# One block of programs for routing and experts, four tiles fetched ahead, and the last batch by halves

### What is the reference?

```python
x = _layernorm(x + _L0_attn_ref(x, ...))   # gated scan over the tokens, then an MLP
# _L0_ffn_ref, on the result x:
abel_out = gelu(xn @ abel_w + abel_b)
topw, topi = top_k(xn @ moe_gate_w + moe_gate_b, 2)      # 2 of 8 experts
h = gelu(einsum('bsd,edh->ebsh', xn, ew1) + eb1)
eo = einsum('ebsh,ehd->ebsd', h, ew2) + eb2
moe_out = einsum('ebsd,bse->bsd', eo, w_dense)
for i in range(3): moe_out = moe_out @ expm(gens[i])
gate = sigmoid(concat([abel_out, moe_out]) @ gc_w + gc_b)
mixed = abel_out * (1 - gate) + moe_out * gate
return _layernorm(x + (x_res + mixed))                   # x_res is the input x
```

### What was edited?

Both parts write into one block, and the clearing and the barrier behind the first part are gone. 41 semaphores that are done with early are allocated ahead, cleared by GpSimd in batch 5 and used again in the second part. Four tiles are fetched in the first part in place of two; two of them are transposed there, as before. At the end every difference and gate is computed by half batches, the last batch's variances are shared between ScalarE and VectorE, and its output is stored tile by tile from two queues.

```diff
-FETCHED = 2
+FETCHED, TURNED = 4, 2
+CLEARED = 5
@@ phase_a
         def sem(name):
-            used.append(ctx.enter_context(nc.semaphore(name)))
-            return used[-1]
+            if name in EARLY:
+                return kept["early"][EARLY.index(name)]
+            return kept["keep"].enter_context(nc.semaphore(name))
-        block = ctx.enter_context(nc.Block())
+        block = kept["block"]
...
+                if i == CLEARED:
+                    nc.gpsimd.sem_clear(range(kept["early"][0].num, kept["early"][-1].num + 1))
...
-            for n in range(FETCHED):
+            for n in range(TURNED):
                 dve.wait_ge(zs_in[n], 64)
                 turn_rows(nc, xt[:, n], xb[:, n], xT_done)
...
-    numbers = sorted(s.num for s in used)
-    nc.gpsimd.sem_clear(range(numbers[0], numbers[-1] + 1))
-    nc.all_engine_barrier()
@@ experts, sync
-                if not (isinstance(q, int) and q < FETCHED):
-                    row = sp.value_load(...)
-                    wait(sp, xT_done, q - 3)
-                    fetch_rows(sp, zs_dram, row, xb[:, k % 4], zs_in[k % 4])
-                if not isinstance(q, int):
-                    load_tags(q, k)
-                elif q >= FETCHED:
-                    if q < 2 * FETCHED:
-                        load_tags(q - FETCHED, k - FETCHED)
-                    load_tags(q, k)
-                    if q == GROUP - 1:
+                if isinstance(q, int) and q < FETCHED:
+                    load_tags(q, k)
+                    if q == FETCHED - 1:
                         for s in ab_stored:
                             sp.wait_ge(s, 16 * BATCHES // 2)
                         sp.wait_ge(abx_stored, 16 * BATCHES)
+                    return
+                row = sp.value_load(...)
+                wait(sp, xT_done, q - 3)
+                fetch_rows(sp, zs_dram, row, xb[:, k % 4], zs_in[k % 4])
+                load_tags(q, k)
...
+                if b == LAST:
+                    wait(sp, res_v, finished_by_vector(b))
+                    for n in vector_tiles(b):
+                        sp.dma_start(rows_of(out, b)[:, n], got[:, b, 0, n, 0:D]).then_inc(out_stored, 16)
+                    return
...
+            sp.wait_ge(xe_tail, 1)
             over_tiles(sp, load, every_four=load_branch)
@@ experts, scalar
-                act.wait_ge(diff_r, differences(b))
-                nc.scalar.activation(gate[:, b], diff[:, b % 2, :, D], ACT.Sigmoid, bias=gc_b[:, :])
+                for h in range(2):
+                    at = slice(h * TT // 2, (h + 1) * TT // 2)
+                    act.wait_ge(diff_r, 2 * b + h + 1)
+                    nc.scalar.activation(gate[:, b, at], diff[:, b % 2, at, D], ACT.Sigmoid, bias=gc_b[:, :])
...
-                for n in range(TT):
+                for n in range(TT if b < LAST else TT // 2):      # squares
...
+            for n in act_tiles(LAST):
+                wait(act, res_r, finished_by_act(LAST - 1) + n + 1)
+                act.dma_start(rows_of(out, LAST)[:, n], got[:, LAST, 0, n, 0:D]).then_inc(out_stored, 16)
@@ experts, vector
                 else:
-                    dve.wait_ge(sum_r, summed(b))
-                    nc.vector.tensor_tensor(diff[:, b % 2], banks[...], abel[:, b], ALU.subtract)
+                    for h in range(2):
+                        at = slice(h * TT // 2, (h + 1) * TT // 2)
+                        dve.wait_ge(sum_r, summed(b) - TT // 2 * (1 - h))
+                        nc.vector.tensor_tensor(diff[:, b % 2, at], banks[...], abel[:, b, at], ALU.subtract)
...
+            def last_spreads():
+                for n in range(TT // 2, TT):
+                    nc.vector.bn_stats(st_c[:, n - TT // 2], mix[:, LAST % MIX, n]).then_inc(st_r, 1)
+                dve.wait_ge(st_r, TT // 2)
+                for n in range(TT // 2, TT):
+                    nc.vector.bn_aggr(mv_c[:, n - TT // 2], st_c[:, n - TT // 2]).then_inc(mv_r, 1)
+                dve.wait_ge(mv_r, TT // 2)
+                wait(dve, rs_r, LAST - 1)
+                nc.vector.tensor_scalar(ve[:, LAST % 2, TT // 2:TT], mv_c[:, :, 1], 1.0, EPS, ALU.mult, ALU.add)
@@ experts, tensor
-                if b > 2:
-                    pe.wait_ge(diff_r, differences(b - 2))
                 pe.wait_ge(got_in[b], 32)
                 for n in range(added_by_vector(b), TT):
+                    if b > 2 and n % (TT // 2) == 0:
+                        pe.wait_ge(diff_r, 2 * (b - 2) + n // (TT // 2) + 1)
```

More of the change, by code:

```diff
@@ L97 @@
 CY2 = (857 - 58 * R177) / 630
+EARLY = ("gens_in0", "gens_in1", "gens_in2", "thr_r", "norm_r", "all_norm", "sq_r", "mat_r", "turned", "aT_r", "prod_done",
+         "coef_r", "rhs_r", "pair_turned", "pair_r", "pair_done", "turnmat_r", "late_turned", "late_copied", "late_done",
+         "late_r", "fill_r", "zs_filled", "vec_in", "w_head", "w_tail", "mean_done", "ident_done", "tok_in", "tok_head",
+         "tok_r", "bias_done", "bias_set", "const_r", "late_in", "plus_one", "turn_r", "eb_done", "w_in_even", "w_in_odd")
+CLEARED = 5
 def phase_a(nc, t, kept, scratch, added):
@@ L113, in pb @@
             return ctx.enter_context(nc.psum_tensor(name, shape, dt))
-        used = []
         def sem(name):
-            used.append(ctx.enter_context(nc.semaphore(name)))
-            return used[-1]
+            if name in EARLY:
+                return kept["early"][EARLY.index(name)]
+            return kept["keep"].enter_context(nc.semaphore(name))
         taken = [0]
@@ L1825, in moe @@
         xe = tile_f[:, 2 * FC * SLOT:2 * (FC + KC) * SLOT].rearrange("p (b k n) -> p b k n", b=2, k=KC)
+        early = [keep.enter_context(nc.semaphore(n)) for n in EARLY]
+        block = keep.enter_context(nc.Block())
         phase_a(nc, t, locals(), scratch, added)
@@ L1846, in pb @@
             return ctx.enter_context(nc.psum_tensor(name, shape, dt))
+        early = list(kept["early"])
         def sem(name):
-            return ctx.enter_context(nc.semaphore(name))
+            return early.pop(0) if early else ctx.enter_context(nc.semaphore(name))
+        LAST = BATCHES - 1
         GROUP, RING = 4, 8
@@ L1887, in experts @@
             "both_r", "diff_r", "gate_r", "mix_r", "mean_r", "spread_r", "ve_r", "rs_r", "shift_r", "res_r")]
-        block = ctx.enter_context(nc.Block())
+        st_r, mv_r = sem("c_st_r"), sem("c_mv_r")
+        st_c, mv_c = sb("st_c", [P, TT // 2, 6]), sb("mv_c", [P, TT // 2, 2])
+        block = kept["block"]
         def added_by_vector(b):
@@ L1897, in differences @@
         def differences(b):
-            return sum(2 if k < 3 else 1 for k in range(b + 1))
+            return 2 * (b + 1)
         def act_tiles(b):
@@ L1953, in load @@
             def load(q, k):
-                if not (isinstance(q, int) and q < FETCHED):
-                    row = sp.value_load(tile_row[0:1, bass.ds(q, 1)], min_val=0, max_val=NE * REGION - SLOT)
-                    wait(sp, xT_done, q - 3)
-                    fetch_rows(sp, zs_dram, row, xb[:, k % 4], zs_in[k % 4])
-                if not isinstance(q, int):
-                    load_tags(q, k)
-                elif q >= FETCHED:
-                    if q < 2 * FETCHED:
-                        load_tags(q - FETCHED, k - FETCHED)
-                    load_tags(q, k)
-                    if q == GROUP - 1:
+                if isinstance(q, int) and q < FETCHED:
+                    load_tags(q, k)
+                    if q == FETCHED - 1:
                         for s in ab_stored:
@@ L1968, in load @@
                         sp.wait_ge(abx_stored, 16 * BATCHES)
+                    return
+                row = sp.value_load(tile_row[0:1, bass.ds(q, 1)], min_val=0, max_val=NE * REGION - SLOT)
+                wait(sp, xT_done, q - 3)
+                fetch_rows(sp, zs_dram, row, xb[:, k % 4], zs_in[k % 4])
+                load_tags(q, k)
             def load_tags(q, k):
@@ L2005, in _ @@
                 store(b)
-            sp.wait_ge(out_stored, 16 * BATCHES)
+            sp.wait_ge(out_stored, 16 * (BATCHES - 1 + TT))
         @block.gpsimd
@@ L2022, in rstd @@
             def rstd(b):
-                pool.wait_ge(ve_r, b + 1)
+                pool.wait_ge(ve_r, b + 1 if b < LAST else b + 2)
                 wait_finished(pool, b - 2)
@@ L2079, in gates_of @@
             def gates_of(b):
-                act.wait_ge(diff_r, differences(b))
-                nc.scalar.activation(gate[:, b], diff[:, b % 2, :, D], ACT.Sigmoid, bias=gc_b[:, :])\
-                    .then_inc(gate_r, 1)
+                for h in range(2):
+                    at = slice(h * TT // 2, (h + 1) * TT // 2)
+                    act.wait_ge(diff_r, 2 * b + h + 1)
+                    nc.scalar.activation(gate[:, b, at], diff[:, b % 2, at, D], ACT.Sigmoid, bias=gc_b[:, :])\
+                        .then_inc(gate_r, 1)
             def spreads(b):
@@ L2113, in _ @@
                     finished(b - 1)
-            finished(BATCHES - 1)
+            finished(LAST)
```

(31 more changed lines are left out.)

### Where does the old version spend its time?

One profiled execution on the slowest core, in us unless ns is written; L12 is line 12 of the kernel. 1 busy time (PEld: TensorE's weight loads), 2 busy tenths in 40 slices (PEclk: granted clock), 3 DMA queues, 4 the chain that ended last, 5 costly groups with the idle time before them and its releaser, 6 DMA issues. The chain is left out here.

```text
span 713.0 us, 16663 instructions
## 1 busy us (share of the span) xinstructions
PE 671.1 (94%) x4747; PEld 509.3 (71%) x4748; DVE 580.4 (81%) x1538; ACT 457.4 (64%) x859; POOL 246.9 (35%) x307
## 2 busy tenths in 40 slices
PE   8899999999999999999999988899999999999890
PEld 8767657566575756658575876688888888887780
DVE  4989768899899999989899887578777877775584
ACT  4246484865849476584947454678778778785175
POOL 2112030033608163360806452134344343343153
PEclk9999999999999999999999999999999999999996
DMA  5653214156553736455764754366666645510794
GB/s 150 196 157 59 89 26 94 60 90 221 111 142 101 155 116 110 157 110 133 250 128 145 232 180 127 64 167 163 163 165 166 160 119 139 150 45 19 243 319 148
DMA packets 124567, 99.22 MB, mean 139 GB/s; under 512 B 60496, under 2 KB 114651, under 8 KB 124380
## 3 DMA queue, kind: packets, MB, share of 16 engines
q1 hardware_dynamic: 108092, 68.82, 33.9%
q0 software_dynamic: 16416, 29.67, 17.7%
HBM read 62.42 MB, written 33.68 MB: 135 GB/s over the span
## 5 line engine op out<-in xcount | busy, mean ns | idle before, releaser
L2016 POOL DMA_INDIRECT scratch_ys<-ye,place x78 | 80.6, 1033 | 148.5 <-ACT ye L2069 112.6
L79 PE MATMUL bank<-words 128*128 128x512 bf16 (+1 forms) x576 | 109.4, 343 | 3.9 <-DVE logits L1103 3.2
L79 PE MATMUL banks<-shared,words 128*128 128x256 bf16 x936 | 108.5, 273 | 4.3 <-PEq L1794 2.5
L79 PE MATMUL banks<-words,shared 128*128 x936 | 110.4, 274 | 1.9 <-DVE yb L2158 0.7
L79 PEld LDWEIGHTS banks<-shared,words 128*128 x936 | 91.2, 98 | 16.2 <-issue 5.5
L79 PEld LDWEIGHTS banks<-words,shared 128*128 128x128 bf16 x936 | 90.5, 98 | 16.7 <-issue 4.4
L79 PEld LDWEIGHTS bank<-words 128*128 128x128 bf16 x576 | 55.6, 98 | 50.3 <-issue 6.6
L79 PE MATMUL bank<-xn_s,mlp_w 128*128 128x512 bf16 x384 | 87.0, 379 | 0.5 <-DVE xn_s L820 0.5
L79 PE MATMUL bank<-mlp_w,shared 128*128 128x256 bf16 x768 | 86.5, 273 | 0.0
L79 PEld LDWEIGHTS bank<-mlp_w,shared 128*128 128x128 bf16 x768 | 75.0, 98 | 10.5 <-issue 0.4
L525 POOL DMA_INDIRECT scratch_zs<-rows,pos x64 | 71.3, 1114 | 31.7 <-issue 17.0
(11 more groups left out here) (260 smaller groups left out, 1234.5 us busy)
## 6 DMA issues: line engine op xcount, KB each, us to landing
fetched<-scratch_zs SPq DMA_DIRECT2D x156, 64.0 KB
words<-scratch_ys SPq DMA_DIRECT2D x14, 514.0 KB, 8.9
scratch_abel<-staged SPq DMA_DIRECT2D x8, 514.0 KB, 3.5
abel_all<-scratch_abel SPq DMA_DIRECT2D x8, 514.0 KB
x_in<-in_x SPq DMA_DIRECT2D x8, 512.0 KB, 4.6
words<-in_out_b_row SPq DMA_DIRECT2D x8, 512.0 KB, 3.9
fetched<-in_mlp_b_row SPq DMA_DIRECT2D x8, 512.0 KB, 3.5
words<-in_x POOLq DMA_DIRECT2D x8, 512.0 KB, 7.8
```

Source lines behind the costliest of these rows:

```text
L79: last = nc.tensor.matmul(dst, lhs(a, k), rhs(b, k), start=start and n == 0, stop=stop and n == total - 1)
L2016: nc.gpsimd.indirect_dma_start(out=ys_dram[:, :], out_offset=bass.IndirectOffsetOnAxis(ap=place[:, k, s:s + 1], axis=0), in_=ye[:, k % 2, ...
```

### How long did it take before?

| | value |
|---|---|
| time, median of 3 | 715.89 us |
| time of the profiled execution | 714.74 us, span 713.0 us |
| busy TensorE | 671.1 us (94%) |
| busy VectorE, ScalarE, GpSimd | 580.4, 457.4, 246.9 us |
| granted TensorE clock, mean | 0.989 |
| barrier between the parts, seen by all engines | 443.5 to 444.4 us |
| last shift to the end of the span | 706.31 to 713.0 us |

### What was predicted before the run?

TensorE was taken as the limit between hand-over and final summation, unaffected by the change. The terms 3.0 + 1.0 + 1.0 + 0.6 = 5.6 us came off 715.9 us, giving 710.3 us, range 706.0 to 714.5 us.

### Faster or slower?

The edit hardly moved the run time (-0.29%).

The changed kernel takes 712.35 us (median of 20 runs) against 714.86 us (20 runs). The ratio is 0.9971, 95% interval 0.9962 to 0.9981: about 2.1 us faster (715 times 0.0029), between 1.4 and 2.7 us. One of the 20 runs of the changed kernel, a slow one of 880.4 us at a mean granted clock of 0.751, is left out of the ratio. The forecast was 5.6 us.

A forecast was written before the change was run, and what follows sets the result against it.

The forecast's parts named there:

- hand-over: From routing to the experts: barrier wait goes, about 1.5 us; SyncE reaches tile 4 some 3 us sooner; 3.0 us together.
- Differences and gates by half batches: Batches at the end: two halves cost 0.16 us more but hide about 0.4 us; 1.0 us over five batches.
- Half the squares of the last batch on VectorE: Last batch: squares take 2.06 us on ScalarE; half go to VectorE, which is otherwise idle there; 1.0 us.
- The store by tile: Last batch: the store starts by tile, behind 707.11 us, instead of after the whole batch; 0.6 us, an estimate.
- The slow side: Tile 0 and tags land 4 us later on crowded queues, extra gates and waits cancel halves: 720 us; slower 0.08.

The follow-up runs named there:

- the hand-over alone: Changed kernel with its one block, no barrier and four tiles fetched ahead, but the end of the kernel before (whole batches, one store): 716.42 us, ratio 1.0011.
- its end alone: Kernel before, two blocks and barrier kept, with the changed end (half batches, squares shared, four stores from two queues): 713.17 us, ratio 0.9974.

### Why was the prediction wrong?

The main cause of the measured outcome: the drain of GpSimd, an instruction on the line that closes the block, ends the kernel, before and after the change, and joining the two blocks made it 2.2 us longer. It took 7.50 us in the kernel before and 9.71 us in the changed one. With one drain added at the hand-over, where GpSimd is idle, the drain at the end took 7.49 us and the kernel 709.1 us; with one added behind the last scatter it took 1.13 us, the last store set the end, and the kernel took 708.6 us.

The 712.35 us lie within the stated 706.0 to 714.5 us, but only because the range is wide: the gain is 2.1 us where 5.6 us were summed, 0.29% where a gain of over 0.5% had a chance of 0.72.

The budget, from the six traces (before; changed; changed with either added drain; each half of the change alone). Times are us, a gain is the difference of the means, and a stretch is compared between the traces that have the new part and those that have the old one:

| stretch | with the old part | with the new part | gain | forecast |
|---|---|---|---|---|
| first fetch of a tile to the first load of the scattered rows | 228.27, 228.99 | 225.50, 226.50, 226.63, 228.50 | 1.8 | 3.0 |
| first load to the last shift | 42.93, 43.48 | 41.79, 40.24, 40.92, 41.49 | 2.1 | 2.0 |
| last shift to the landing of the last store | 4.28, 4.27 | 3.86, 3.86, 3.85, 3.86 | 0.4, hidden by the drain | 0.6 |
| last shift to the end of the drain | two blocks: 6.42, 6.42 | one block: 8.63, 8.63; one with the drain at the hand-over: 6.42; with it behind the last scatter: 0.05 | -2.2 | not seen |

The sum is 1.8 + 2.1 - 2.2 = 1.7 us; measured were 2.1 us, 1.4 to 2.7 us.

Point by point:

- The drain, which is not in the forecast, is the step that failed the sum. The forecast counted the barrier between the parts as 1.5 us of waiting that goes. The first block's end also had a drain of GpSimd, 2.27 us at 434.3 us, which was hidden because the other engines still worked until 443 us. Removing the block did not remove that work but moved it behind everything else.
- The hand-over was to bring 3.0 us: the barrier and what can only begin behind it go, and tile 4 comes 3 us sooner. The mechanism was right. In the profiled execution of the changed kernel TensorE is idle for 0.25 us in place of 2.50 us around the old barrier. The size was too high. Tile 4 lands 22.4 to 24.0 us after the first fetch is issued in the four traces with the new hand-over, against 25.4 and 25.9 us, 2.3 us sooner on average, and 0.5 us of this is lost again behind the experts: the first load comes 2.3 to 2.7 us after GpSimd's last scatter ends, against 1.8 and 2.3 us. The reason for that loss was not tried. Over the four traces the whole stretch is 1.8 us shorter, between -0.2 and 3.5 us from pair to pair of traces. In one of the four TensorE's clock fell to half just behind the wait for tile 4, and in one of the two with the old part at 443.6 us; between the traces without such a fall the gain is 2.1 us.
- Differences and gates by half batches were to hide the gate, 0.2 us for each of five batches, 1.0 us. The mechanism was right: VectorE no longer waits 0.33 us for the gate, and it is 3.83 in place of 3.99 us from one batch's difference to the next. But over the four steps from the fourth batch's difference to the last one's the traces with the new end took 15.3 to 16.4 us against 15.9 and 16.0 us, 0.3 us less on average. Another 1.1 us came ahead of the fourth batch's difference (17.6 to 19.4 us from the first load, against 19.2 and 19.7 us), where nothing was forecast and no cause was tried. That the second row of the table comes out near its forecast is in part luck.
- Half the squares of the last batch on VectorE were to bring 1.0 us. Right in kind; from its difference to its shift the last batch went from 7.80 to 7.11 us, 0.7 us.
- The store by tile was to bring 0.6 us. The last store did land 0.4 us sooner after the last shift, but this term should not have been in the sum. The last store was not the end: in the kernel before, the drain already ended 2.1 us behind it. The row at 707.11 us, from which the forecast took the store's start, is ScalarE's sequencer on the line that closes the block; the store is issued at 707.62 us, and the chain of waits shows neither its landing nor the drain.

So the hand-over alone, with its drain carried to the end, brings nothing that can be measured (716.4 against 715.4 us, ratio 0.9995 to 1.0027), and what the change gains is about what its end alone gains (ratio 0.9974 alone, 0.9971 for the whole). The slow side that the prediction named, four fetches and the last store of the branch crowding the queues, did not come about: the DMA engines were full for a while (share 1.00 at 334 GB/s from 444.5 to 447 us), but the first expert product starts 8.4 us after the first fetch is issued, against 10.3 us before.

What stays open: whether the clock falls more often with the new hand-over than with the old one. The traces show it near the hand-over once in four with the new one and once in two with the old one. The mean granted clocks of all runs do not settle it: 0.986 with the hand-over alone (ten runs), 0.987 before (19 runs), 0.989 with the whole change (19 runs), so the new hand-over stands at both ends.

### What carries over to other kernels?

Before a gain at the end is counted, find the instruction that ends last: where the engine named by a wait had long been done, look at the sequencers' own instructions on the line that closes the block. A barrier that is taken out may have paid for something in passing, here a drain that cost nothing in the middle and its full 2.2 us at the end. Where the drain at the end sets the time, a drain put by hand into a stretch in which GpSimd waits anyway can take the work off the end: here one line behind the last scatter brought the ratio from 0.9971 to 0.9897, more than the whole change had brought.

### What did the runs show of the hardware?

GpSimd's drain is not paid by the idle time in front of it. In the kernel before, GpSimd had 13.5 us with nothing to do after its last scatter, and the drain 44 us behind that scatter still took 7.50 us; in the changed kernel one issued behind the last scatter took 8.65 us from the scatter's end, and left 1.13 us to the drain at the end. It repeats to 0.01 us: 7.50, 7.49 and 7.50 us in three kernels, 9.71 and 9.71 us in two, 2.27 and 2.27 us at the hand-over. It depends on what GpSimd did since its last drain, but it does not go by the number of transfers: 2.27 us after 64 scatters and 24 accumulating transfers of the first part, 6.4 us (7.50 less GpSimd's last power operation, during which the drain had begun) after the 78 scatters of the second. That the transfers are what it works off is not shown; the eight power operations and twelve scalings of rows behind the added drain left it no more than 0.1 us. The Trainium skill, in "Perfetto Trace Analysis" under "Sequencer-only Instruction (DRAIN, etc)", says that the profile's start of such an instruction is the moment its semaphores are met and its end the end of its execution; by that the 9.71 us hold no wait for a semaphore of another engine, and this trace agrees, since no other engine and no DMA is at work in the last 4.7 us of it. The first 1.05 us of it are GpSimd's own last power operation.

TensorE's clock falls to 1.2 GHz for a short stretch in some executions and not in others, behind stretches in which TensorE waits a good part of the time. In the batches at the end of the changed kernel (the window and its length in us, busy us and instructions of PE, PEld, DVE, ACT and POOL, then granted clock, DMA share, GB/s):

```profile
665.00:668.30 3.30, 1.36 (x7) 0.87 (x6) 3.23 (x12) 0.37 (x2) 0.00 (x0) 1.00 1.08 367
668.30:671.70 3.40, 3.40 (x10) 2.58 (x9) 1.44 (x3) 2.19 (x9) 0.00 (x0) 0.50 1.09 349
```

and in the kernel with the drain at the hand-over:

```profile
665.00:668.30 3.30, 1.93 (x9) 1.33 (x8) 2.77 (x10) 0.59 (x2) 0.00 (x0) 1.00 1.07 365
668.30:671.70 3.40, 2.11 (x9) 1.54 (x10) 2.85 (x8) 2.56 (x10) 0.23 (x1) 1.00 1.09 350
```

The stretch from the first load of the scattered rows to the last shift took 41.79 us with that fall, and 40.24, 40.92 and 41.49 us in the three traces that have the same new end and no fall in it. With the drain behind the last scatter TensorE was busy for 0.44 us of the 3.00 us from 458 to 461 us, and the clock stayed at 1.00; with the hand-over alone it was busy for 1.05 us of them, and the clock fell.

The same happened near 21 us in the kernel before, with the drain behind the last scatter and with the hand-over alone (0.51 granted from 21.6 to 25.1 us in the trace before, 1.00 in the changed kernel's, with TensorE busy for 1.71 and 1.72 of the 3.60 us ahead of it), and the first fetch of a tile then came at 434.8 to 435.4 us in place of 433.5 us in the other three. This is where the profiled executions got their 1.6 us of difference ahead of the change.
